# First loads as pieces of one array, the last maxima of the first half moved forward, and no warming matmuls behind the scores

## The edit

Constants needed first, x, the context and the three projection weights become pieces of one array in DRAM and in SBUF, loaded by five transfers in place of eight; the first context chunk comes with wk, the second with wq, the third with wv. V(10) goes behind M(0, 3). VectorE makes its low part of K(1, 3) behind the maxima of M(0, 3), and that of wv earlier. The matmuls of keep_clock behind the scores are taken out, of the first ones 12 of 16 stay, and 2 of 3 behind the transposes of x.

```diff
+C_CTX[0] = C_X + D
+C_WK = C_CTX[0] + DC * EDGES[1]
+C_WQ = C_WK + DC * D
+C_CTX[1] = C_WQ + DC * D
+C_WV = C_CTX[1] + DC * (EDGES[2] - EDGES[1])
+C_CTX[2] = C_WV + DC * D
+C_CTX[3] = C_CTX[2] + DC * (EDGES[3] - EDGES[2])
+C_FRONT = C_CTX[3] + DC * (T - EDGES[3])
+FRONT = (0, C_CTX[0], C_WQ, C_WV, C_CTX[3], C_FRONT)
...
-    order += M(0, 1) + V(3, 4) + K(2) + M(1, 1) + V(5, 6, 7, 8) + M(0, 2) + K(3) + V(9, 10) + M(0, 3)
-    order += V(11, 12) + [("MB", 0)]
+    order += M(0, 1) + V(3, 4) + K(2) + M(1, 1) + V(5, 6, 7, 8) + M(0, 2) + K(3) + V(9) + M(0, 3)
+    order += V(10, 11, 12) + [("MB", 0)]
...
-            sp.dma_start(const[:, 0:C_FIRST], io["table"][:, 0:C_FIRST]).then_inc(first_loaded, 16)
-            load_context(0)
-            sp.dma_start(wk[:].rearrange("p c n -> p (c n)"), io["wk"]).then_inc(wk_loaded, 16)
-            sp.dma_start(wq[:].rearrange("p c n -> p (c n)"), io["wq"]).then_inc(wq_loaded, 16)
-            load_context(1)
-            sp.dma_start(wv[:].rearrange("p c n -> p (c n)"), io["wv"]).then_inc(wv_loaded, 16)
-            load_context(2)
-            load_context(3)
-            sp.dma_start(const[:, C_FIRST:C_END], io["table"][:, C_FIRST:C_END]).then_inc(const_loaded, 16)
+            for i, loaded in enumerate(front_loaded):
+                at = slice(FRONT[i], FRONT[i + 1])
+                sp.dma_start(front[:, at], io["front"][:, at]).then_inc(loaded, 16)
+            sp.dma_start(const[:], io["table"]).then_inc(const_loaded, 16)
...
-            keep_clock(16, what=warm)
+            keep_clock(12, what=warm)
...
                 if c == 0:
                     pe.wait_ge(identr_ready, 1)
-                    pe.wait_ge(klo_ready, DC * NCH)
+                pe.wait_ge(klo_ready, DC * NCH - 1 + c)
...
                 c, p = STEPS[s]
+                if p == 0:
+                    pe.wait_ge(klo_ready, DC * NCH - 1 + c)
                 if s == 0:
-                    pe.wait_ge(klo_ready, DC * NCH)
...
-                    keep_clock(3, what=warm)
+                    keep_clock(2, what=warm)
...
             pe.wait_ge(small_ready, 2)
-            keep_clock(1)
             project_out(1)
 
             def turn_rows(n, src):
 
-                keep_clock(2)
                 pe.wait_ge(src_ready, n)
...
-                keep_clock(1)
                 pe.wait_ge(ht_ready, n)
...
-                keep_clock(6)
                 pe.wait_ge(kn_ready, n)
...
-                keep_clock(2)
                 pe.wait_ge(qt_ready, n)
...
-                keep_clock(1)
...
-                keep_clock(3, bank[1])
                 pe.wait_ge(oln_ready, n)
...
-                keep_clock(1, bank[1])
                 pe.wait_ge(olt_ready, n)
...
             turn_rows(3, x2c)
-            keep_clock(3)
...
                 if item[0] == "K":
-                    keep_k_lo(*item[1:])
+                    if item != ("K", 1, NCH - 1):
+                        keep_k_lo(*item[1:])
                     if item == ("K", 1, 0):
                         split_lo(1)
-                    elif item == ("K", 0, 1):
                         dve.wait_ge(vhi_ready, 1)
-                        dve.tensor_tensor(w_lo[:, :, D:2 * D], wv[:], w_hi[:, :, D:2 * D].bitcast(F32),
+                        dve.tensor_tensor(w_lo[:, :, D:2 * D], wv, w_hi[:, :, D:2 * D].bitcast(F32),
                                           ALU.subtract).then_inc(vlo_ready, 1)
...
                         keep_max(*item[1:], f)
+                    if item == ("M", 0, NCH - 1):
+                        keep_k_lo(1, NCH - 1)
```

More of the change, by code:

```diff
@@ L52 @@
 C_X = C_BK + DC
-C_FIRST = C_X + D
-C_ROPE = C_FIRST
+C_CTX = [0] * NCH
+C_CTX[0] = C_X + D
[7 more added lines that the diff above has]
+FRONT = (0, C_CTX[0], C_WQ, C_WV, C_CTX[3], C_FRONT)
+C_ROPE = 0
 C_RANK = C_ROPE + 4 * DH
@@ L72, in rope_table, with first_constants @@
     return np.stack([np.stack([cos, cos], -1), np.stack([-sin, sin], -1)], 1).reshape(NQ, 2 * DH)
+def first_constants():
+    c = np.zeros((P, C_BQ), np.float32)
+    c[:, C_IDENT:C_HEAD] = np.eye(P)
+    c[:, C_HEAD:C_EPS] = np.arange(P)[:, None] // DH == np.arange(HC)[None, :]
+    c[:, C_EPS:C_BQ] = [LN_EPS, RMS_EPS * LN_EPS, RMS_EPS]
+    return c
 def shape_constants():
-    row = np.arange(P)
     two = lambda a: np.concatenate([a, a], 0)
     c = np.zeros((P, C_SHAPE), np.float32)
-    c[:, C_IDENT:C_HEAD] = np.eye(P)
-    c[:, C_HEAD:C_EPS] = row[:, None] // DH == np.arange(HC)[None, :]
     c[:, C_ROPE:C_RANK] = two(np.concatenate([rope_table(1e6), rope_table(1e4)], 1))
@@ L84, in shape_constants @@
     c[:, C_MASK:C_FOLD] = two(np.where(np.arange(NQ)[None, :] >= np.arange(NQ)[:, None], 0.0, NEG))
-    c[:, C_EPS:C_BQ] = [LN_EPS, RMS_EPS * LN_EPS, RMS_EPS]
     c[:, C_FOLD:C_SHAPE] = two(np.eye(NQ))
@@ L139, in perceiver @@
         const = sb("const", [P, C_END])
-        ident = const[:, C_IDENT:C_HEAD]
-        x_in, bo_row = const[:, C_X:C_FIRST], const[:, C_BO:C_END]
+        front = sb("front", [P, C_FRONT])
+        ident = front[:, C_IDENT:C_HEAD]
+        x_in, bo_row = front[:, C_X:C_X + D], const[:, C_BO:C_END]
         x_bo = sb("x_bo", [P, D])
@@ L145, in perceiver @@
         xn_t = sb("xn_t", [P, DC, NQ])
-        wq = sb("wq", [P, DC, D])
-        wk, wv = (sb(n, [P, DC, D]) for n in ("wk", "wv"))
+        wq, wk, wv = (front[:, at:at + DC * D].rearrange("p (c n) -> p c n", c=DC) for at in (C_WQ, C_WK, C_WV))
         w_hi, w_lo = (sb(n, [P, DC, 2 * D], F32R) for n in ("w_hi", "w_lo"))
         wo_pad = sb("wo_pad", [P, 4, DM])
-        bq_col, bk_col, bv_col = const[:, C_BQ:C_BK], const[:, C_BK:C_X], const[:, C_BV:C_NORM]
-        raw = sb("raw", [P, DC * T])
+        bq_col, bk_col, bv_col = front[:, C_BQ:C_BK], front[:, C_BK:C_X], const[:, C_BV:C_NORM]
         ctx_hi, ctx_lo = (sb(n, [P, DC, TP], F32R) for n in ("ctx_hi", "ctx_lo"))
@@ L183, in perceiver @@
         x1 = sb("x1", [P, D])
-        free, taken = raw, [0]
+        free, taken = front[:, C_CTX[1]:C_FRONT], [0]
         def over_raw(r, n):
@@ L215, in perceiver @@
         xt_ps, q_ps = bank[4], bank[5]
-        first_loaded, const_loaded, wq_loaded, wk_loaded, wv_loaded = (
-            sem(n) for n in ("first_loaded", "const_loaded", "wq_loaded", "wk_loaded", "wv_loaded"))
-        ctx_loaded = [sem(f"ctx_loaded{n}") for n in range(NCH)]
+        first_loaded, keys_loaded, queries_loaded, values_loaded, last_loaded = front_loaded = [
+            sem(n) for n in ("first_loaded", "keys_loaded", "queries_loaded", "values_loaded", "last_loaded")]
+        ctx_loaded = [keys_loaded, queries_loaded, values_loaded, last_loaded]
+        const_loaded = sem("const_loaded")
         wo_loaded = sem("wo_loaded")
@@ L266, in raw_part @@
         def raw_part(n):
-            at = slice(DC * EDGES[n], DC * EDGES[n] + DC * width(n, real=True))
-            return at, raw[:, at].rearrange("p (c t) -> p c t", c=DC)
+            return front[:, C_CTX[n]:C_CTX[n] + DC * width(n, real=True)].rearrange("p (c t) -> p c t", c=DC)
         def max_banks(c, n, f):
@@ L279, in _ @@
         def _(sp):
-            def load_context(n):
-                at = raw_part(n)[0]
-                sp.dma_start(raw[:, at], io["ctx_t"][:, at]).then_inc(ctx_loaded[n], 16)
-            sp.dma_start(const[:, 0:C_FIRST], io["table"][:, 0:C_FIRST]).then_inc(first_loaded, 16)
-            load_context(0)
-            sp.dma_start(wk[:].rearrange("p c n -> p (c n)"), io["wk"]).then_inc(wk_loaded, 16)
-            sp.dma_start(wq[:].rearrange("p c n -> p (c n)"), io["wq"]).then_inc(wq_loaded, 16)
-            load_context(1)
-            sp.dma_start(wv[:].rearrange("p c n -> p (c n)"), io["wv"]).then_inc(wv_loaded, 16)
-            load_context(2)
-            load_context(3)
-            sp.dma_start(const[:, C_FIRST:C_END], io["table"][:, C_FIRST:C_END]).then_inc(const_loaded, 16)
+            for i, loaded in enumerate(front_loaded):
+                at = slice(FRONT[i], FRONT[i + 1])
+                sp.dma_start(front[:, at], io["front"][:, at]).then_inc(loaded, 16)
+            sp.dma_start(const[:], io["table"]).then_inc(const_loaded, 16)
             sp.dma_start(wo_pad[:, :, 0:D], io["wo"].rearrange("p (j n) -> p j n", j=4)).then_inc(wo_loaded, 16)
@@ L315, in split_lo @@
                 pool.wait_ge(hi_ready, n + 1)
-                pool.tensor_tensor(ctx_lo[:, e, c], raw_part(n)[1][:, e], ctx_hi[:, e, c].bitcast(F32),
+                pool.tensor_tensor(ctx_lo[:, e, c], raw_part(n)[:, e], ctx_hi[:, e, c].bitcast(F32),
                                    ALU.subtract).then_inc((lo0_ready, lo1_ready)[e], 1)
@@ L322, in spread_queries @@
                 pool.tensor_tensor(dst[:, c], src[:, c, :].bitcast(F32).unsqueeze(1).to_broadcast([P, HC, NQ]),
-                                   const[:, C_HEAD:C_EPS].unsqueeze(2).to_broadcast([P, HC, NQ]),
+                                   front[:, C_HEAD:C_EPS].unsqueeze(2).to_broadcast([P, HC, NQ]),
```

(37 more changed lines are left out.)

## What the kernel has to compute

```python
# x: (8, 64, 256), ctx: (8, 1601, 256), fp32 throughout, 16 heads of 16
q, k, v = heads(layernorm(x) @ Wq + bq), heads(ctx @ Wk + bk), heads(ctx @ Wv + bv)
x = x + merge(softmax(q @ k.T / sqrt(16)) @ v) @ Wo + bo
h = layernorm(x)                       # two causal attention layers with rope and normed q, k
a = h + global_latent_attn(rmsnorm(h, norm1_w))     # k, v through a latent of 64
x = x + a + local_gqa_attn(rmsnorm(a, norm2_w))     # 4 key heads
h = layernorm(x)
probs = softmax(h @ router_w.T + router_b)          # 8 experts, the first of the best is taken
x = x + (h @ expert_w[best].T + expert_b[best]) * max(probs)
```

## Baseline

| | us |
|---|---|
| Median of 3 runs | 95.37 (95.34 to 95.40) |
| The profiled execution's own time | 95.33 |
| Its span, on the slowest core | 93.5 |
| PE busy | 85.0 (91%) |
| DVE busy | 42.1 (45%) |
| ACT busy | 41.9 (45%) |
| POOL busy | 36.7 (39%) |

### One profiled run, no edit

The page is one execution under the profiler, slowest core; times in us unless marked ns, Lnnn a source line. Parts: engine busy times, 40 slices in busy tenths (PEclk is TensorE's granted clock), DMA queues, the critical chain, the costliest instruction groups (busy, mean ns, idle before and its releaser), DMA issues.

```text
span 93.5 us, 2465 instructions; the slowest of 8 cores (92.6 to 93.5 us)
## 1 busy us (share of the span) xinstructions
PE 85.0 (91%) x1044; PEld 57.8 (62%) x1044; DVE 42.1 (45%) x100; ACT 41.9 (45%) x93; POOL 36.7 (39%) x57
## 2 busy tenths in 40 slices
PE   5997787999999969899999999999989999999970
PEld 2334655879789859777778888753535363535420
DVE  0216457883679592044493080064522343225910
ACT  5220747704452664967537566603731272124020
POOL 3130095899700008998999980000400240012000
PEclk9999999999999999999999999999999999999999
DMA  1989999999700000000000000000000000000001
GB/s 33 192 224 320 261 262 291 371 372 308 266 28 0 0 0 0 7 0 7 0 7 4 7 4 7 0 0 7 0 0 0 0 4 0 7 0 0 0 0 28
DMA packets 3051, 7.05 MB, mean 75 GB/s; under 512 B 280, under 2 KB 1760, under 8 KB 2912
## 3 DMA queue, kind: packets, MB, share of 16 engines
q1 hardware_dynamic: 3040, 6.90, 24.9%
HBM read 6.83 MB, written 0.07 MB: 74 GB/s over the span
## 4 chain that ended last, share of the span: by engine, by line
PE 67%; DVE 13%; DMA 6%; ACT 5%; issue 2%; POOL 1%; SPq 1%; DVEq 0%
PE banks L508 11%; PE banks L459 9%; PE banks L533 7%; PE banks L445 7%; DMA wk<-wk_dram 6%; PE banks L473 5%; PE banks L407 4%; PE banks L684 4%; DVE maxima L898 3%; PE banks L518 3%; PE banks L667 2%; PE banks L656 2%; PE banks L620 2%; PE banks L485 1%; POOL ctx_lo L316 1%
## 5 line engine op out<-in xcount | busy, mean ns | idle before, releaser
L898 DVE TENSOR_REDUCE maxima<-banks 128x2 f32<-128x896 f32 (+2 forms) x16 | 15.3, 988 | 8.0 <-PE banks L473 8.0
L780 ACT ACTIVATE probs<-banks 128x1024 f32<-128x1024 f32 (+1 forms) x14 | 13.5, 963 | 7.6 <-PE banks L518 7.6
L407 PE MATMUL banks<-ident_b 128*128 128x512 bf16 x38 | 11.1, 382 | 0.0
L316 POOL TENSOR_TENSOR ctx_lo<-raw,ctx_hi 128x448 fp32r<-128x448 f32 (+2 forms) x6 | 6.0, 1020 | 8.9 <-ACT ctx_hi L718 8.9
L733 ACT ACTIVATE k_hi<-banks,const 128x448 fp32r<-128x448 f32 (+2 forms) x8 | 4.8, 596 | 9.7 <-PE banks L445 9.7
L533 PE MATMUL banks<-probs,v 128*17 128x64 f32 (+1 forms) x416 | 8.3, 220 | 0.3 <-ACT probs L780 0.3
L459 PE MATMUL banks<-w_hi,ctx_hi 128*128 128x256 f32 (+1 forms) x26 | 7.8, 300 | 0.6 <-DVE w_lo L920 0.6
L885 DVE SCALAR_TENSOR_TENSOR k_lo<-banks,const,k_hi 128x448 fp32r<-128x448 f32 (+2 forms) x8 | 5.1, 636 | 6.0 <-ACT k_hi L733 6.0
L533 PEld LDWEIGHTS banks<-probs,v 128*17 128x17 f32 (+1 forms) x416 | 6.1, 97 | 2.3 <-issue 1.3
L407 PE MATMUL banks<-warm 128*128 128x512 bf16 x19 | 6.6, 514 | 1.0 <-DVE warm L861 1.0
L459 PE MATMUL banks<-w_lo,ctx_hi 128*128 128x256 f32 (+1 forms) x26 | 7.3, 282 | 0.0
(11 more groups left out here) (174 smaller groups left out, 163.1 us busy)
## 6 DMA issues: line engine op xcount, KB each, us to landing
ew<-expert_w_dram SPq DMA_DIRECT2D x1, 2048.0 KB, 15.1
raw<-ctx_t_dram SPq DMA_DIRECT2D x2, 448.0 KB, 8.1
wo_pad<-wo_dram SPq DMA_DIRECT2D x1, 512.0 KB, 11.8
raw<-ctx_t_dram SPq DMA_DIRECT2D x1, 449.0 KB, 10.5
lqkv<-l_wqkv_dram SPq DMA_DIRECT2D x1, 384.0 KB, 10.9
raw<-ctx_t_dram SPq DMA_DIRECT2D x1, 256.0 KB, 4.3
wk<-wk_dram SPq DMA_DIRECT2D x1, 256.0 KB, 5.9
wq<-wq_dram SPq DMA_DIRECT2D x1, 256.0 KB, 6.3
```

The lines of the kernel that those rows point to most:

```text
L316: pool.tensor_tensor(ctx_lo[:, e, c], raw_part(n)[1][:, e], ctx_hi[:, e, c].bitcast(F32), ALU.subtract).then_inc((lo0_ready, lo1_ready)[e], 1)
L407: pe.matmul(idle, what[:], what[:].unsqueeze(1).to_broadcast([P, 4, P]), start=True, stop=True)
L780: act.activation(probs[s % PR][0:r, :, 0:n].rearrange("p h t i q -> p h t (i q)"), s_bank[0:r, s % SC * 2:s % SC * 2 + 2, 0:n * HALF * NQ] ...
L898: dve.tensor_reduce(maxima[:, c, 2 * f:2 * f + 2, n], max_banks(c, n, f)[:, :, 0:width(n, real=True)], AX.X, ALU.max).then_inc(m_taken, 1)
```

## On the chip

The kernel now needs 9.3% more time.

The changed kernel takes 104.2 us (median of 4 runs, 103.77 to 104.28) against 95.38 us before in the same session: 1.093 times as long, 95% interval 1.091 to 1.095. The time is outside the predicted range of 92.6 to 100.0 us; the direction was forecast.

The account below looks back on a forecast made before the run. The front's wait for first weights, the row maxima and the clock were taken to set the time: 95.37 - 0.7 - 0.4 - 0.7 - 0.3 = 93.3, plus 4 is 97.3 us; prediction 97.0 us, range 92.6 to 100.0.

Parts of the forecast that it names:

- the granted clock behind the scores: Attention layers and first experts: without warming matmuls some cores fall from 2.4 towards 1.2 GHz, costing 4 us net in all.
- core 4 of the kernel before: Stretch from 90 us: about a microsecond of idleness was taken as enough to lower the clock, averaging 0.86 from 91.5 us.
- the prediction's sum of 97.3 us: Whole kernel: 93.3 us after the gains, plus 4 us for the slower clock.
- the router's warming matmuls: Ahead of the router: removing the warming matmuls there saves a few tenths, taken as 0.3 us.
- the front: First loads: longer rows in five pieces bring the first pair sooner, 0.7 us taken of VectorE's 2.49 us idle.
- the moved order: First half's last maxima: one value tile behind them, 0.7 us; value weights' low part made earlier, 0.4 us.
- three groups of matmuls that could double: Probabilities' product, 1.05 us in each layer, and first expert matmuls, 2.64 us: up to twice as long, 4.7 us together.
- the matmuls stood in waits and saved almost nothing: Behind the scores: warming matmuls lie mostly where TensorE would wait anyway, such as six of 1.46 us; removal saves nearly nothing.
- The strongest way to the other side: Attention layers: real matmuls keep the clock at 2.4 GHz, giving 93.3 us; no separate chance, 0.38 for faster overall.

## Looking back

### Why the prediction was wrong

**The main cause is the granted clock behind the scores, and the prediction named it.** Taking the warming matmuls out of the two attention layers and the experts leaves TensorE at work for 2.75 us of 6 on the slowest core, and the granted clock falls from 2.4 to 1.2 GHz on all eight cores for more than 20 us. With those matmuls alone put back the changed kernel took 97.11 us in place of 104.2; with them alone taken out, the kernel before took 103.38 us in place of 95.25. The Trainium skill (TensorE: Matmul & The Clock Gate, What's actually happening) says that activity releases a throttle that is otherwise on. The traces agree: the granted clock went from 1.00 to 0.50 when the warming matmuls were gone, and back to 1.00 on the experts. The forecast rested on core 4 of the kernel before, whose clock fell after the last matmul. There the idleness was about 1.4 us and not a microsecond: the last work ended at 90.43 us, and the mean of 0.86 from 91.5 to 92 us puts the fall at about 91.9 us.

**The first step that failed was the size of this term.** From the prediction's sum of 97.3 us to the measured 104.2 us it is 6.9 us: about 3.4 for this term (7.1 measured, 4 less 0.3 for the router's warming matmuls forecast), about 3.4 for the front and 0.2 for the moved order. The prediction took 4 us, because three groups of matmuls that could double (the product with the probabilities in both layers and the first experts) came to 4.7 us and the clock was thought to come back on the experts. Behind the scores the traces show 6.9 us, and the runs 7.1 to 8.1. The three groups were too few: the probabilities' product took 0.85 us more in each layer, the output projection 0.89 more in each (2.00 against 1.11), the second layer's first product 0.56 more (1.35 against 0.79), the first experts' matmuls 1.74 more, and these six come to 5.8 us, with transposes and the products of queries and keys as the rest. Counting only the examples and then taking less than their sum was the mistake. The clock did come back on the experts, but only after 24 matmuls of theirs had cost 1.74 of the 2.64 us that a full doubling would have added.

**That the matmuls stood in waits and saved almost nothing was right.** Between a fall that costs 7 us and a saving of some 0.4 us ahead of the router (from the end of the last transpose to the logits' first matmul 0.75 us before, 0.37 after) there is nothing to weigh.

**The second step that failed was the front: forecast to gain 0.7 us, it lost 2.7.** The prediction said that the first pair of pieces (the first context chunk and the keys' weights) would come sooner and saw that the queries' weights now land with a larger piece, but priced that at part of a gain. On the slowest core the keys' weights did come 0.7 us sooner (6.79 against 7.49 us), on two others later (7.68 against 6.95 us on one), while the queries' projection started at 10.49 us in place of 9.35. The Trainium skill (DMA: Bandwidth & Descriptors, Why a DMA increments its semaphore by 16 and not by 1) states that a DMA's engines finish independently and that only the full count of its semaphore means that all data has landed. So what is joined waits for its last byte; the trace agrees, with 1.26 us of TensorE's idleness put down to that piece. And the second effect was missed altogether: that wait, and five warming matmuls fewer ahead of the first pair, let the clock fall on half of the cores, which ran at 1.2 GHz from about 10 to 17 us. On core 4 it fell at about 9.1 us, after an idle microsecond from 7 to 8 us ahead of the keys' first product and before the queries' projection at 10.22 us, so there the joined piece was not what let it fall. On these four TensorE had been idle for 1.0 to 1.6 us of the 4 from 6 to 10 us, against at most 0.85 on any core before. But the four cores that held their clock had idled for 0.8 to 1.5 us of them, so these sums do not tell which core falls; what does stays open.

**What the front's parts cost.** Taking the runs as steps from one kernel to the next, the order moved gives 94.45 us; long rows with the queries' weights apart 94.41; the joined piece 96.03; fewer warming matmuls at the front 97.11; none behind the scores 104.2. (The last is from another session, whose kernel before took 95.38 in place of 95.25 to 95.35.) In this order the joined piece costs 1.6 us, and the shorter warm-up 1.1. In the other order, with the warm-up shortened first (96.06 us) and the piece joined then (97.11), it is 1.65 us for the warm-up and 1.05 for the piece. Only the sum of 2.7 us is firm: each opens an idle stretch in which the clock can fall, and with either put right alone it still fell in most executions. Nor is the front's loss the clock alone: with the piece joined and all warming matmuls back, one execution took 95.29 us with no core's mean clock below 0.99, 0.9 us more than 94.41. Long rows with the queries' weights apart measured 94.41 us against 94.45 us for the moved order alone, so of the 0.7 us forecast for the loads nothing showed.

**The moved order was right.** The prediction took 0.7 us for one value tile and 0.4 for the low part of the value weights, 1.1 together; with that part alone the kernel before went from 95.35 to 94.45 us, 0.9 less.

**The strongest way to the other side, 93.3 us with the clock held, did not come.** It needed the real matmuls to hold the clock; with TensorE busy for 0.57 us of the 2 us from 68 us on the slowest core, they did not, and no other core kept it either.

### What to carry to other kernels

A matmul whose result nobody reads can hold the clock: 38 of them, most of them in waits where they cost nearly nothing, were worth 8.1 us. Before such matmuls are taken out of waits, add up every matmul of the stretch that would run at half the clock, not a few examples, and expect to pay well into the next dense stretch (3.4 us into the experts here). When loads are joined for longer rows, the first reader of the smaller part waits for the whole piece; join only what is needed together, and look at what the wait does to the clock, since a fallen clock comes on top of it. Moving independent work behind the last item that a long chain waits for (here one value tile of 0.7 us) gained by itself: with the low parts moved too it was 0.9 us.

### What the runs showed that was not expected

- The clock falls with TensorE far from idle: on the slowest core of the changed kernel it was busy for 1.12, 0.57 and 1.06 us of three stretches of 2 us, never idle for longer than 1.43 us at a time, and the clock fell in the third.
- The clock stayed low through busy stretches. At the low clock TensorE of the slowest core was busy for 1.41 us of the stretch from 76 to 78 us, and stayed at 0.50; on cores 0 and 2 it was busy for all 2.00 us of that stretch, between stretches with 0.93 and 0.92, and stayed at 0.50 too. It came back in the experts, after successive stretches of 2.00 us of work.
- The clock's return hardly followed the work: with only the matmuls behind the scores taken out of the kernel before, the experts began 1.6 us earlier than in the changed kernel (90.58 against 92.19 us), and the clock came back only about 0.4 us earlier by the mean clocks of the stretch from 94 us (0.72 and 0.61), so an earlier start bought back only part of itself.
- A front where the clock falls on some cores only makes the time scatter. With the queries' weights apart and the short warm-up, the same program took 94.0 to 94.75 us in three runs and 95.9 to 96.35 us in seven, by whether one or two of eight cores lost their clock for long; since the slowest core counts, a fall on nine of the 80 cores in these ten runs decides the median.
